# A two-layer attention and expert kernel: X first on the DMA queue, and a new order of the stages on every engine

## The chip, the cores and the metric

The kernel runs on the eight cores of one Trainium2 chip. The metric is the device time of one execution in microseconds (us), taken at the slowest core. The engines of a core are named as in the profile: PE is TensorE's matrix unit, DVE is VectorE, ACT is ScalarE, POOL is GpSimd, and SP is SyncE, which issues all DMAs here.

## What is computed

Four batches of 512 rows of width 128 go through two layers. Each layer normalises the rows, lets them attend to 32 context rows of their batch with 16 heads of width 8, and adds the result; then it normalises again, lets experts work on the rows, and adds that.

```python
x = x + tanh(g_xattn[0]) * attention(layernorm(x), ctx, ctx)           # 16 heads, 32 keys
x = x + tanh(g_ffn[0])   * expert_choice(layernorm(x))                 # 8 experts
x = x + tanh(g_xattn[1]) * attention(layernorm(x), ctx, ctx, mask)
x = x + tanh(g_ffn[1])   * top4_of_16_and_2_shared(layernorm(x))

# expert_choice: each expert takes the 256 of the 2048 rows with its highest softmax
Sm = softmax(xf @ Wr + br);  G, idx = top_k(Sm.T, 2048 // 8)
mid = silu(tokens @ Wu + bu); out = mid @ W_down + b_down
y = zeros.at[idx].add(G * out)
```

An expert of layer one chooses among all 2048 rows. So whether a row is chosen depends on the rows of all four batches.

## The kernel before

Each core owns 256 rows, two tiles of 128. To learn which of its rows the experts of layer one choose, every core computes layer one's attention and router for all four batches (sixteen tiles), and then only its own two tiles go through the experts and through layer two. No core waits for another.

**Order by hand.** Nothing loops at run time. Four strings (ORDER, L83 to L114) list the stages of PE, ACT, DVE and POOL one by one; an engine goes through its string strictly in order and waits on semaphores. SP issues its DMAs in the order of L383 to L407. A stage is written NAME:a:b. For most names b is the batch or, in layer two, the own tile. A product writes to one of eight PSUM banks (TP, PQ, SM0, SM1, ST0, ST1, PV, SU; `bank_uses`, L122), and each use of a bank waits until the use before it has been read (L302). Where the order of PE's stages changes, so do these waits.

**Start.** ID (L905) is a product of zeros that keeps PE at work; ID:0:10 is ten of them. X[0] comes in two halves (L383, L385), the weights in parts; EARLY (L384) holds the gates, the router, the key and the context weights. SC (ACT's L462 and DVE) and TH (L1352 to L1356) make tanh of the four gates: ACT takes an exponential, DVE does the rest.

**Layer one, attention, per batch b.** LS:0:b (DVE, L1054) takes row statistics, RS (ACT, L477) the deviation by a logarithm and an exponential, LA (DVE, L1081) the normalised rows XN. LN (PE L694, ACT L484) turns them, Q (PE L664, ACT's two copies L503) makes the queries. K and KW (PE L652, DVE L1340) are keys, KR, KH and C4 key blocks, V values (L684). SM:a:b (PE L706, DVE L1098) computes scores of tile a to find their maxima, NM and NT turn these, M0 (L1147) makes the mask rows. ST (PE L738, ACT L527) computes the scores and their exponentials, PV (L771) the sums and the weighted values, WG (DVE L1128) their product, O (PE L795) the projection together with the raw rows, with the router's logits beside it.

**Layer one, choosing.** LS:1, RS:1 are the statistics behind the attention. R0 (DVE, L1155) reads the logits out of bank PQ, which Q also uses; RM, RE, RP make probabilities; PX (DVE, L349) spreads them and TT (PE L829, ACT's copy TAB L594) turns them. PR, CM, RK, RT and PK count which own row beats which, CS and RL (DVE, L1217) compare with the other batches' rows, FL makes flags. F1 (PE, L866) adds them up in banks PQ and ST1, F2 (PE, L874) spreads the result, G0 (DVE, L1252) makes the gates. WQ, WR and, on POOL, CM, BO, WO and XB prepare weights.

**Layer one, experts of the own rows.** LA:1:0 and LN:1:0 normalise and turn them. UP0:0 to 11 (PE L879, ACT L556) are hidden products in banks ST0 and ST1, DN:0 to 7 (PE L888) the down products of the eight experts, BD (ACT L564, DVE L1260) combines them with the gates, and Z (PE L913) adds up the result.

**Layer two** does the same for two tiles: LS:2, RS:2, LA:2, LN:2 (L703), SM:4, NT:1, ST:1, PV:1, O:1, then LS:3 to LN:3, R1, GA, TG (gates), UP1, SG, DN1. V:1 makes its values, M1 its mask rows, WR:2 and WR:3 prepare weights for it. XT (PE L811, ACT L610) turns the rows that O:1 takes as second operand. XB:0 and XB:1 on DVE prepare the residual rows, FA ends the kernel, and SP sends the result out (L410).

Of the kernel before, what the change touches and what calls it, by code (L numbers as in the profile page):

```python
# [16 lines left out]
TB = S // 128  # L17
NT = B * TB
# [8 lines left out]
R1, EH, TOP1 = 16, 64, 4  # L27
# [25 lines left out]
for _n, _w in (("gates", 4), ("wr1", R1), ("ident", D), ("wr0", E0), ("cols", 6), ("col_scales", 4), ("headcol4", HC), ("headcol", H),  # L53
# [20 lines left out]
TP, PQ, SM0, SM1, ST0, ST1, PV, SU = range(8)  # L74
# [40 lines left out]


# [84 lines left out]
def build(nc, x, x_t, mask_t0, mask_t1, weights, w_up, w_down, w_up1, w_dn1, out):  # L201
# [15 lines left out]
    with ExitStack() as ctx:  # L217
        def sb(name, shape, dt=F32):
            return ctx.enter_context(nc.sbuf_tensor(name, shape, dt))
# [31 lines left out]
        KH = [sb("KH0", [128, B * HC * SK]), sb("KH1", [128, H * SK])]  # L251
        KW, KR = sb("KW", [128, H * SK]), sb("KR", [128, B + 1, H * SK], F32R)
# [21 lines left out]
        PG, sel, G0 = sb("PG", [128, OT, E0]), sb("sel", [128, OT, E0]), sb("G0", [128, OT, E0])  # L274
# [41 lines left out]
        x_rest_in = sem("x_rest_in")  # L316
# [57 lines left out]
        def _(sp):  # L374
            def weights_part(n):
                at = slice(W_PARTS[n], W_PARTS[n + 1])
                sp.dma_start(W[:, at], weights[:, at]).then_inc(w_in[n], 16)
# [1150 lines left out]
```

## Time and profile before

| | before |
|---|---|
| Median of 3 runs (lowest, highest) | 110.25 us (110.06, 110.29) |
| The profiled execution: its time | 110.54 us |
| its span on the slowest core, core 4 | 108.8 us |
| spans of the eight cores | 106.7 to 108.8 us |
| PE busy | 97.7 us (90%) |
| PE weight loads busy | 63.9 us (59%), beside PE |
| DVE busy | 78.7 us (72%) |
| ACT busy | 62.0 us (57%) |
| POOL busy | 11.6 us (11%) |
| DMA | 7.89 MB, most of it before 30 us |

The table is of core 4, from its first to its last instruction; the time of the execution lies 1.74 us above that span. In the profile a matmul's busy time includes waiting in PE's pipeline, so 90% doesn't say that PE works at its peak. The granted clock is what the chip allows TensorE; 1.000 is 2.4 GHz and the lower level is 1.2 GHz. The name of a stage doesn't stand in the profile; its line does.

### The profile page before, as it was taken

The page shows a single profiled execution, that of the slowest core. Times are in us where ns is not written, and L with a number is a line of the kernel's source. Part 1 is how long each engine was busy: PE and PEld are TensorE (multiplying, and loading weights), DVE is VectorE, ACT ScalarE, POOL GpSimd, SP SyncE. Part 2 cuts the span into 40 slices and gives each one's busy share as a digit, 9 for nine tenths or more (in the row PEclk, how much of TensorE's full clock was granted, in tenths as well). Part 3 has the DMA queues.
Part 4 walks back from the last instruction along what each step waited for, and adds up shares of the span by engine and source line. Part 5 has one row for each costly group of instructions (what it writes and reads, how often), then busy time and mean ns, then how long its engine had stood idle before and what let it go on. Part 6 is the DMA issues. An engine that isn't in the chain of part 4 may idle for free.

```text
span 108.8 us, 1899 instructions; the slowest of 8 cores (106.7 to 108.8 us)
## 1 busy us (share of the span) xinstructions
PE 97.7 (90%) x617; PEld 63.9 (59%) x617; DVE 78.7 (72%) x286; ACT 62.0 (57%) x136; POOL 11.6 (11%) x20
## 2 busy tenths in 40 slices
PE   6997978799899999979999899999795899689991
PEld 2243633338326567543772698888692686378890
DVE  5199989999998899689878467479497701887331
ACT  4024547470899967589935996960256226583500
POOL 3010008995000000040000000000000000000000
PEclk9999999999999999999999999999999669999999
DMA  2999999998210000000000000000000000000001
GB/s 58 195 260 224 335 309 285 359 356 264 95 47 34 3 0 0 6 0 0 0 3 0 0 6 0 0 0 0 0 0 0 6 0 0 0 3 0 6 13 35
DMA packets 3473, 7.89 MB, mean 73 GB/s; under 512 B 402, under 2 KB 1330, under 8 KB 3464
## 3 DMA queue, kind: packets, MB, share of 16 engines
q1 hardware_dynamic: 3464, 7.78, 24.2%
q8 instruction: 5, 0.08, 0.3%
q14 instruction: 4, 0.03, 0.1%
HBM read 7.65 MB, written 0.13 MB: 72 GB/s over the span
## 4 chain that ended last, share of the span: by engine, by line
PE 56%; DVE 16%; ACT 4%; issue 3%; DVEq 0%
PE bank L898 10%; PE bank L886 4%; PE bank L965 4%; PE bank L940 3%; PE bank L761 3%; PE bank L805 3%; PE bank L785 3%; PE bank L808 3%; DVE XN L1095 3%; PE bank L724 3%; PE bank L791 2%; DVE stats L1071 2%; DVE acc L1269 2%; PE bank L746 2%; PE bank L725 2%
## 5 line engine op out<-in xcount | busy, mean ns | idle before, releaser
L1103 DVE TENSOR_REDUCE mx<-bank 128x16 f32<-128x512 f32 x18 | 11.9, 681 | 1.4 <-PE bank L725 1.3
L898 PE MATMUL bank<-wdn,MID 128*128 128x256 f32 (+1 forms) x48 | 11.2, 382 | 0.0
L898 PEld LDWEIGHTS bank<-wdn,MID 128*128 128x128 f32 (+1 forms) x48 | 8.9, 190 | 1.2
L469 ACT ACT_TABLE_LOAD x7 | 9.0, 1283 | 0.1
L538 ACT ACTIVATE PT<-bank 128x512 f32<-128x512 f32 x16 | 8.3, 602 | 0.9 <-PE bank L751 0.9
L1133 DVE TENSOR_TENSOR AT<-bank,AT 128x512 f32<-128x512 f32 (+1 forms) x6 | 3.3, 556 | 7.3 <-ACT AT L554 7.2
L724 PE MATMUL bank<-KR,QR 128*128 128x512 f32 x16 | 8.1, 524 | 0.0
L481 ACT ACTIVATE log_var<-mv,eps 128x4 f32<-128x4 f32 (+1 forms) x12 | 3.6, 297 | 7.7 <-DVE mv L1074 7.5
L911 PE MATMUL bank<-idle 128*128 128x512 bf16 x18 | 6.9, 542 | 1.1 <-POOL idle L415 1.1
L1196 DVE SCALAR_TENSOR_TENSOR beats<-PRW,P,W 128x256 bf16<-128x256 f32 x16 | 7.4, 526 | 0.0
L886 PE MATMUL bank<-XT,wup 128*128 128x256 f32 (+1 forms) x24 | 7.1, 390 | 0.0
L725 PE MATMUL bank<-W,shift 128*128 128x512 bf16 x18 | 7.0, 390 | 0.0
L805 PE MATMUL bank<-W,XBT 128*128 128x136 f32 x32 | 6.4, 280 | 0.4 <-ACT TAB L596 0.4
L703 PE MATMUL bank<-W,XN 128*128 128x128 f32 x22 | 4.7, 291 | 2.2 <-DVE XN L1095 2.1
L428 POOL TENSOR_SCALAR XBT<-XBT,bo_col 128x512 f32<-128x512 f32 x4 | 6.4, 1611 | 0.2 <-POOL bo_col L437 0.2
L524 ACT ACTIVATE shift<-bank 32x512 bf16<-32x512 bf16 (+1 forms) x6 | 2.8, 472 | 6.3 <-PE bank L734 6.3
L1071 DVE BATCH_NORM_STATS2 stats<-bank 128x6 f32<-128x128 f32 x20 | 5.0, 289 | 1.8 <-PE bank L808 1.7
L808 PE MATMUL bank<-W,AT 128*128 128x136 f32 x32 | 6.3, 279 | 0.0
L1224 DVE TENSOR_SCALAR_CACHE_REDUCE unread<-TAB,cuts 128x512 bf16<-128x512 f32 (+1 forms) x8 | 5.2, 673 | 1.4 <-ACT TAB L596 1.3
L703 PEld LDWEIGHTS bank<-W,XN 128*128 128x128 f32 x22 | 2.8, 140 | 5.6 <-issue 3.9
L1095 DVE TENSOR_SCALAR XN<-X,mv,rstd 128x128 f32<-128x128 f32 x18 | 5.6, 369 | 0.3 <-ACT rstd L482 0.2
L805 PEld LDWEIGHTS bank<-W,XBT 128*128 128x128 f32 x32 | 5.1, 190 | 1.0 <-issue 0.8
(181 smaller groups left out, 210.9 us busy)
## 6 DMA issues: line engine op xcount, KB each, us to landing
XBT<-in_x_t SPq DMA_DIRECT2D x4, 256.0 KB, 12.5
wdn<-in_w_down SPq DMA_DIRECT2D x2, 512.0 KB
X<-in_x SPq DMA_DIRECT2D x3, 256.0 KB, 11.7
wup<-in_w_up SPq DMA_DIRECT2D x1, 682.0 KB, 9.5
W<-in_weights SPq DMA_DIRECT2D x1, 620.5 KB, 11.7
wdn<-in_w_dn SPq DMA_DIRECT2D x1, 576.0 KB, 21.0
wup<-in_w_up SPq DMA_DIRECT2D x1, 576.0 KB, 17.3
W<-in_weights SPq DMA_DIRECT2D x1, 456.0 KB, 12.6
```

The source lines that it names most:

```text
L469: act.preload_act_table_set(name)
L538: act.activation(PT[:, b % 2, c, :], bank[k][:], ACT.Exp).then_inc(read_out[k], 1)
L703: ins = pe.transpose(bank[k][:, 128 * j:128 * j + 128], rows, ident)
L724: pe.matmul(bank[k][:], rows, KR[:, at, :], start=True, stop=False)
L725: fill(k)(pe.matmul(bank[k][:], masks, w16("mask_rows"), start=False, stop=True))
L805: pe.matmul(o, XBT[:, S * b + 128 * j:S * b + 128 * j + 128], w("ident", E0), start=True, stop=False)
L808: ins = pe.matmul(o, AT[:, b % 2, t], w("wo0", E0), start=False, stop=True)
L886: fill(k)(pe.matmul(bank[k][0:fn, 0:OWN], wup[:, g, f0:f0 + fn], XT1[:, 0, :], start=True, stop=True))
L898: ins = pe.matmul(bank[k][:, 2 * D * (g % 2):2 * D * (g % 2) + 2 * D], MID[0:rows_in, NF * g + f, 128 * j:128 * j + 128], wdn[0:rows_in, f ...
L1095: dve.tensor_scalar(out_rows, rows, mv[:, t, 0:1], rstd[:, t:t + 1], ALU.subtract, ALU.mult)\
L1103: dve.tensor_reduce(mx[:, at, :], bank[k][:].rearrange("p (h k) -> p h k", h=H), AX_X, ALU.max)\
L1196: dve.scalar_tensor_tensor(beats[:, e, j, :], PRW[:, e, :], P0[:, j, e:e + 1], ties[:, j, :], ALU.subtract, ALU.is_lt).then_inc(beats_done, 1)
```

## The change

SP issues the second half of X[0] ahead of EARLY. On all four engines the stages stand in a new order. Which stages there are, and what each computes, stays as it was, except for the idle products: all sixteen of the start stand ahead of K now (2 and 14, before 10 and, behind K, 6), and ahead of LN:3 there are six where there were two. As the banks' waits follow PE's order, some uses of a bank now wait for other stages than before.

- DVE: LS:0:0 stands ahead of SC, TH and M0 near the start; R0:0:0 ahead of LS:0:3; M1 and WR:3 in layer two (M1 stood before SM:0:3); V:1 behind NM:1:1; PX and the beats CM earlier.
- PE: WR:0 between SM:1:0 and LN:0:1; DN:2 behind F1, DN:7 behind F2; WR:3 and V:1 around LN:2:0; both XT between SM:4:0 and SM:4:1; UP1, SG and DN1 in a new order.
- ACT: RS:0:3 behind Q:0:2; RT behind UP0:11; XT:0:1 ahead of the turned maxima of layer two.
- POOL: BO ahead of WO.

```diff
@@ -82,35 +82,35 @@
 
 ORDER = {
     "tensor": """
-        ID:0:10 K:0:0 ID:1:6 LN:0:0 Q:0:0 V:0:0 SM:0:0 SM:1:0 LN:0:1 SM:2:0 SM:3:0 Q:0:1 NT:0:0 ST:0:0 WR:0:0
-        WR:1:0 SM:0:1 PV:0:0 SM:1:1 LN:0:2 SM:2:1 SM:3:1 O:0:0 NT:0:1 ST:0:1 Q:0:2 LN:1:0 PV:0:1 LN:0:3 SM:0:2
-        SM:1:2 UP0:0:0 SM:2:2 Q:0:3 SM:3:2 WQ:1:0 UP0:1:0 SM:0:3 PR:0:0 SM:1:3 UP0:2:0 PR:1:0 SM:2:3 UP0:3:0
-        PR:2:0 NT:0:2 UP0:4:0 SM:3:3 O:0:1 ST:0:2 K:1:0 NT:0:3 TT:0:0 PV:0:2 PR:3:0 ST:0:3 O:0:2 RK:0:0 KW:1:0
-        PV:0:3 UP0:5:0 TT:0:1 RT:0:0 UP0:6:0 O:0:3 UP0:7:0 UP0:8:0 DN:0:0 TT:0:2 DN:1:0 DN:4:0 UP0:9:0 TT:0:3
-        UP0:10:0 UP0:11:0 DN:2:0 F1:0:0 DN:6:0 DN:3:0 WR:2:0 DN:7:0 DN:5:0 F2:0:0 Z:0:0 Z:1:0 V:1:0 LN:2:0
-        LN:2:1 SM:4:0 WR:3:0 XT:0:0 SM:4:1 NT:1:0 ST:1:0 NT:1:1 ST:1:1 XT:0:1 PV:1:0 PV:1:1 O:1:0 O:1:1
-        ID:11:2 LN:3:0 UP1:0:0 TG:0:0 UP1:1:0 LN:3:1 UP1:2:0 SG:1:0 SG:0:0 DN1:8:0 TG:0:1 UP1:0:1 UP1:1:1
-        DN1:4:0 SG:0:1 UP1:2:1 DN1:5:0 DN1:0:0 DN1:3:0 DN1:2:0 SG:1:1 DN1:6:0 DN1:1:0 DN1:8:1 DN1:7:0 DN1:3:1
-        DN1:1:1 DN1:0:1 DN1:2:1 DN1:6:1 DN1:4:1 DN1:5:1 DN1:7:1""",
+        ID:0:2 ID:1:14 K:0:0 LN:0:0 Q:0:0 V:0:0 SM:0:0 SM:1:0 WR:0:0 LN:0:1 SM:2:0 SM:3:0 Q:0:1 NT:0:0 ST:0:0
+        WR:1:0 SM:0:1 PV:0:0 SM:1:1 LN:0:2 SM:2:1 SM:3:1 O:0:0 NT:0:1 ST:0:1 LN:1:0 Q:0:2 PV:0:1 SM:0:2
+        UP0:0:0 LN:0:3 SM:1:2 UP0:1:0 SM:2:2 Q:0:3 SM:3:2 UP0:2:0 SM:0:3 PR:0:0 SM:1:3 UP0:3:0 PR:1:0 SM:2:3
+        UP0:4:0 PR:2:0 NT:0:2 SM:3:3 O:0:1 WQ:1:0 ST:0:2 K:1:0 NT:0:3 TT:0:0 PV:0:2 PR:3:0 ST:0:3 O:0:2 RK:0:0
+        KW:1:0 PV:0:3 TT:0:1 UP0:5:0 DN:0:0 O:0:3 DN:1:0 TT:0:2 RT:0:0 UP0:6:0 UP0:7:0 DN:4:0 TT:0:3 UP0:8:0
+        UP0:9:0 UP0:10:0 UP0:11:0 F1:0:0 DN:5:0 DN:2:0 DN:3:0 WR:2:0 DN:6:0 F2:0:0 DN:7:0 Z:0:0 Z:1:0 WR:3:0
+        LN:2:0 V:1:0 LN:2:1 SM:4:0 XT:0:0 XT:0:1 SM:4:1 NT:1:0 ST:1:0 NT:1:1 ST:1:1 PV:1:0 PV:1:1 O:1:0 O:1:1
+        ID:11:6 LN:3:0 UP1:1:0 TG:0:0 UP1:2:0 LN:3:1 SG:1:0 SG:0:0 DN1:8:0 UP1:0:0 UP1:1:1 TG:0:1 UP1:0:1
+        DN1:5:0 SG:0:1 SG:1:1 DN1:3:0 UP1:2:1 DN1:1:0 DN1:4:0 DN1:0:0 DN1:8:1 DN1:2:0 DN1:1:1 DN1:5:1 DN1:4:1
+        DN1:0:1 DN1:3:1 DN1:6:0 DN1:7:0 DN1:6:1 DN1:2:1 DN1:7:1""",
     "scalar": """
-        RS:0:0 LN:0:0 RS:0:1 Q:0:0 LN:0:1 Q:0:1 NT:0:0 ST:0:0 RS:0:2 PV:0:0 LN:0:2 NT:0:1 RS:1:0 ST:0:1 RS:0:3
-        LN:1:0 RE:0:0 Q:0:2 PV:0:1 LN:0:3 UP0:0:0 Q:0:3 UP0:1:0 PR:0:0 UP0:2:0 PR:1:0 PR:2:0 UP0:3:0 NT:0:2
-        UP0:4:0 RS:1:1 ST:0:2 TT:0:0 NT:0:3 WD:0:0 PV:0:2 PR:3:0 ST:0:3 RS:1:2 RK:0:0 RE:1:2 KW:1:0 PV:0:3
-        TT:0:1 UP0:5:0 UP0:6:0 RS:1:3 RT:0:0 RE:3:3 UP0:7:0 TT:0:2 UP0:8:0 UP0:9:0 TT:0:3 UP0:10:0 UP0:11:0
-        BD:0:0 BD:1:0 RS:2:0 RS:2:1 LN:2:0 LN:2:1 XT:0:0 NT:1:0 NT:1:1 ST:1:0 ST:1:1 XT:0:1 PV:1:0 PV:1:1
-        RS:3:0 R1:0:0 RS:3:1 LN:3:0 R1:0:1 UP1:0:0 LN:3:1 UP1:2:0 UP1:1:0 UP1:0:1 UP1:1:1 UP1:2:1""",
+        RS:0:0 LN:0:0 RS:0:1 Q:0:0 LN:0:1 Q:0:1 NT:0:0 ST:0:0 RS:0:2 PV:0:0 LN:0:2 NT:0:1 RS:1:0 ST:0:1 LN:1:0
+        Q:0:2 RS:0:3 RE:0:0 PV:0:1 LN:0:3 UP0:0:0 Q:0:3 UP0:1:0 PR:0:0 UP0:2:0 PR:1:0 UP0:3:0 UP0:4:0 PR:2:0
+        NT:0:2 WD:0:0 RS:1:1 ST:0:2 NT:0:3 TT:0:0 PV:0:2 PR:3:0 ST:0:3 RS:1:2 RK:0:0 RE:1:2 KW:1:0 PV:0:3
+        TT:0:1 UP0:5:0 RS:1:3 TT:0:2 RE:3:3 UP0:6:0 UP0:7:0 TT:0:3 UP0:8:0 UP0:9:0 UP0:10:0 UP0:11:0 RT:0:0
+        BD:0:0 BD:1:0 RS:2:0 RS:2:1 LN:2:0 LN:2:1 XT:0:0 XT:0:1 NT:1:0 NT:1:1 ST:1:0 ST:1:1 PV:1:0 PV:1:1
+        RS:3:0 R1:0:0 RS:3:1 LN:3:0 R1:0:1 UP1:2:0 UP1:1:0 LN:3:1 UP1:0:0 UP1:0:1 UP1:1:1 UP1:2:1""",
     "vector": """
-        SC:0:0 LS:0:0 C4:0:0 K:0:0 LA:0:0 LS:0:1 KH:0:0 KR:0:0 M0:0:0 LA:0:1 SM:0:0 SM:1:0 SM:2:0 SM:3:0
-        NM:0:0 TH:0:0 KR:0:1 M0:0:1 M0:0:2 V:0:0 WR:0:0 KR:0:3 LS:0:2 SM:0:1 LA:0:2 WR:1:0 SM:1:1 WG:0:0
-        SM:2:1 SM:3:1 NM:0:1 LS:1:0 LS:0:3 R0:0:0 LA:1:0 KR:0:2 RM:0:0 LA:0:3 RP:0:0 M0:0:3 SM:0:2 SM:1:2
-        WG:0:1 SM:2:2 WQ:1:0 PG:0:0 SM:3:2 NM:0:2 M1:0:0 SM:0:3 CM:0:0 SM:1:3 SM:2:3 SM:3:3 NM:0:3 LS:1:1
-        R0:0:1 K:1:0 PX:0:0 CM:1:0 CM:2:0 WG:0:2 CM:3:0 LS:1:2 R0:0:2 RM:1:2 RP:1:2 PK:0:0 PX:0:1 PX:0:2
-        CS:0:0 WG:0:3 LS:1:3 CS:0:1 R0:0:3 RM:3:3 RP:3:3 PX:0:3 CS:0:2 RL:0:0 CS:0:3 FL:0:0 PK:1:0 CS:1:0
-        CS:1:1 CS:1:2 CS:1:3 RL:1:0 FL:1:0 G0:0:0 BD:0:0 BD:1:0 LS:2:0 XB:0:0 LS:2:1 WR:2:0 LA:2:0 XB:1:0
-        LA:2:1 V:1:0 SM:4:0 WR:3:0 NM:1:0 SM:4:1 NM:1:1 WG:1:0 WG:1:1 LS:3:0 R1:0:0 LS:3:1 LA:3:0 R1:0:1
-        GA:0:0 LA:3:1 TG:0:0 GA:1:1 TG:0:1 SG:0:0 SG:1:0 SG:0:1 SG:1:1 FA:0:0 FA:1:0""",
+        LS:0:0 SC:0:0 C4:0:0 TH:0:0 LA:0:0 M0:0:0 K:0:0 LS:0:1 KR:0:0 LA:0:1 KH:0:0 SM:0:0 SM:1:0 WR:0:0
+        SM:2:0 SM:3:0 NM:0:0 KR:0:1 KR:0:2 V:0:0 WR:1:0 M0:0:1 M0:0:2 LS:0:2 SM:0:1 LA:0:2 SM:1:1 WG:0:0
+        SM:2:1 SM:3:1 NM:0:1 LS:1:0 M0:0:3 LA:1:0 R0:0:0 KR:0:3 LS:0:3 RM:0:0 LA:0:3 SM:0:2 SM:1:2 SM:2:2
+        RP:0:0 SM:3:2 SM:0:3 SM:1:3 PG:0:0 NM:0:2 WG:0:1 PX:0:0 CM:0:0 SM:2:3 SM:3:3 LS:1:1 NM:0:3 WQ:1:0
+        R0:0:1 K:1:0 CM:1:0 CM:2:0 WG:0:2 CM:3:0 LS:1:2 R0:0:2 RM:1:2 RP:1:2 PX:0:1 PK:0:0 CS:0:0 PX:0:2
+        WG:0:3 LS:1:3 R0:0:3 RM:3:3 RP:3:3 PX:0:3 CS:0:1 CS:0:2 CS:0:3 RL:0:0 FL:0:0 PK:1:0 CS:1:0 CS:1:1
+        CS:1:2 CS:1:3 RL:1:0 FL:1:0 G0:0:0 BD:0:0 BD:1:0 LS:2:0 M1:0:0 WR:2:0 LS:2:1 LA:2:0 XB:0:0 WR:3:0
+        LA:2:1 XB:1:0 SM:4:0 NM:1:0 SM:4:1 NM:1:1 V:1:0 WG:1:0 WG:1:1 LS:3:0 R1:0:0 LS:3:1 LA:3:0 R1:0:1
+        GA:0:0 LA:3:1 TG:0:0 GA:1:1 SG:1:0 SG:0:0 TG:0:1 SG:0:1 SG:1:1 FA:0:0 FA:1:0""",
     "gpsimd": """
-        CM:0:0 WO:0:0 BO:0:0 XB:0:0 XB:0:1 WO:1:0 XB:0:2 XB:0:3 KH:1:0""",
+        CM:0:0 BO:0:0 WO:0:0 XB:0:0 XB:0:1 WO:1:0 XB:0:2 XB:0:3 KH:1:0""",
 }
 
 
@@ -381,8 +381,8 @@
 
             half = TB // 2
             sp.dma_start(X[:, 0:half, :], x[0][:, 0:half, :]).then_inc(x_in[0], 16)
+            sp.dma_start(X[:, half:TB, :], x[0][:, half:TB, :]).then_inc(x_rest_in, 16)
             weights_part(EARLY)
-            sp.dma_start(X[:, half:TB, :], x[0][:, half:TB, :]).then_inc(x_rest_in, 16)
             weights_part(QUERIES)
             sp.dma_start(mask0[64:96, 0:S], mask_t0[0]).then_inc(mask_in[0], 16)
             sp.dma_start(X[:, TB:2 * TB, :], x[1]).then_inc(x_in[1], 16)
```

## Rows read from the trace of the kernel before

**Rows 1.** The page, granted TensorE clock in 40 slices, tenths of full speed:

```profile
PEclk9999999999999999999999999999999669999999
```

**Rows 2.** The cores: span and mean granted clock:

```profile
core 0: 107.2 us, clock 1.000
...
core 4: 108.8 us, clock 0.984
```

**Rows 3.** DMA issues of core 4: KB each, us from issue to landing:

```profile
X<-in_x SPq DMA_DIRECT2D x2, 128.0 KB, 3.5
...
W<-in_weights SPq DMA_DIRECT2D x1, 221.0 KB, 4.3
```

**Rows 4.** The view of line 385 on core 4, its transfer:

```profile
DMA to landing us min/median/max: 4.3/4.3/4.3
```

**Rows 5.** Timeline, core 4, first 8 us: start, us, operation [idle before, releaser]:

```profile
1.09 4.45 PE L911 MATMUL bank<-idle 128*128 128x512 bf16 x10 [1.09 <-POOL idle L415]
...
1.16 0.42 SPq L377 DMA_DIRECT2D W<-in_weights  x1
...
1.63 0.42 SPq L385 DMA_DIRECT2D X<-in_x  x1
...
5.44 0.21 ACT L462 ACTIVATE g_tanh<-W 128x4 f32<-128x4 f32 x1 [3.44 <-DMA W<-in_weights]
...
5.52 0.92 DVE L1071 BATCH_NORM_STATS2 stats<-X 128x6 f32<-128x128 f32 x4
...
6.95 0.30 ACT L481 ACTIVATE log_var<-mv,eps 128x4 f32<-128x4 f32 x1 [1.30 <-DVE mv L1074]
...
7.59 1.11 DVE L1095 TENSOR_SCALAR XN<-X,mv,rstd 128x128 f32<-128x128 f32 x4 [0.17 <-ACT rstd L482]
```

**Rows 6.** Timeline of DVE, core 4, 12 to 39 us:

```profile
12.59 1.28 DVE L1103 TENSOR_REDUCE mx<-bank 128x16 f32<-128x512 f32 x2
...
14.10 1.29 DVE L1103 TENSOR_REDUCE mx<-bank 128x16 f32<-128x512 f32 x2 [0.23 <-PE bank L725]
...
15.86 0.16 DVE L1354 TENSOR_SCALAR g_tanh<-g_tanh 128x4 f32<-128x4 f32 x1
...
22.05 1.61 DVE L1095 TENSOR_SCALAR XN<-X,mv,rstd 128x128 f32<-128x128 f32 x4
...
28.20 0.86 DVE L1071 BATCH_NORM_STATS2 stats<-X 128x6 f32<-128x128 f32 x4
...
29.40 0.22 DVE L1163 TENSOR_TENSOR LG<-bank,rstd 128x16 f32<-128x16 f32 x2
...
29.88 0.60 DVE L1095 TENSOR_SCALAR XN<-X,mv,rstd 128x128 f32<-128x128 f32 x2
...
38.67 0.28 DVE L1152 TENSOR_SCALAR shift<-mask 32x256 bf16<-32x256 int32 x1
```

**Rows 7.** Timeline of PE, core 4, 29 to 78 us:

```profile
29.69 1.10 PE L670 MATMUL bank<-XT,W 128*128 128x512 f32 x2 [0.29 <-DVE LG L1163]
...
47.88 0.63 PE L834 MATMUL bank<-W,PX 128*128 128x128 f32 x4 [0.60 <-DVE PX L354]
...
61.70 0.47 PE L805 MATMUL bank<-W,XBT 128*128 128x136 f32 x2 [0.45 <-ACT TAB L596]
...
63.65 1.02 PE L886 MATMUL bank<-XT,wup 128*128 128x256 f32 x4
...
71.94 0.17 PE L871 MATMUL bank<-flag,W 128*128 128x1 bf16 x1
...
77.49 0.17 PE L877 MATMUL bank<-flag,ones 128*128 128x8 bf16 x1
```

**Rows 8.** Timeline of DVE and ACT, core 4, 65 to 72 us:

```profile
65.58 0.26 DVE L1163 TENSOR_TENSOR LG<-bank,rstd 128x16 f32<-128x16 f32 x2 [0.18 <-ACT rstd L482]
...
70.47 0.84 ACT L561 ACTIVATE MID<-bank,W 128x256 f32<-128x256 f32 x2
```

**Rows 9.** Timeline of PE and ACT, core 4, 82 to 92 us:

```profile
82.71 0.30 PE L703 MATMUL bank<-W,XN 128*128 128x128 f32 x1 [0.88 <-DVE XN L1095]
...
90.98 0.27 ACT L610 ACTIVATE X2T<-bank 128x128 f32<-128x128 f32 x1
```

**Rows 10.** Timeline of PE, core 0, at the same product:

```profile
82.49 0.30 PE L703 MATMUL bank<-W,XN 128*128 128x128 f32 x1 [0.88 <-DVE XN L1095]
```

**Rows 11.** The page, costliest groups: count, busy us, mean ns of one, idle before:

```profile
L538 ACT ACTIVATE PT<-bank 128x512 f32<-128x512 f32 x16 | 8.3, 602 | 0.9 <-PE bank L751 0.9
```

## The prediction

> **What bounds the kernel now.** I read the page first, then the cores, then the profiled core's timeline engine by engine. The page's row of the granted clock [rows 1] shows full speed everywhere but in two slices, at 82 to 87 us. The view of the cores [rows 2] says what that is worth: core 0 never leaves full speed and spans 107.2 us, core 4 spans 108.8.
>
> The timeline of core 4 then falls into four stages. (a) To 5.44 us everything waits for the first part of the weights (EARLY) [rows 5]. (b) From there to 29.4 us VectorE (DVE) hardly rests, and TensorE (PE) waits for it; this ends when R0 of batch 0 reads out bank PQ and Q of batch 2 may start, at 29.69 [rows 6, 7]. (c) From 29.69 to 77.49 PE is nearly gapless; the last product there, F2, releases the gates [rows 7]. (d) Then comes layer two, a chain of short steps over three engines, in which PE waits and its clock falls [rows 1, 9].
>
> The measured time of this execution is 110.54 us, 1.74 beyond its span, and 0.29 above the median of the plain runs, 110.25. I sum changes on core 4 and take them off 110.25.
>
> **Start.** X's second half passes EARLY on SyncE's queue, nothing else moves there. EARLY (221 KB) is issued one place later (0.47 us, 1.16 to 1.63 [rows 5]) behind 128 KB more [rows 3]; it landed at 5.44, so I take 5.91, between 5.44 (the queue has room) and 6.0. Today what is issued second and third is the same bytes together, and the third landed at 1.63 + 4.3 = 5.93 [rows 4, 5]. The statistics now stand first on DVE and need X alone; they end before 6.0. What is left behind EARLY is the exponential of the gates (0.21) and the two of the deviation, which today take from 6.95 to 7.59 [rows 5]: 5.91 + 0.21 + 0.64 = 6.76. TH, moved here, puts three instructions (0.5 us [rows 6]) in front of LA on DVE, behind that same exponential; behind it queue LA and M0, and PE's first turn waits for LA. So LA starts at about 6.9 instead of 7.59.
>
> PE now runs all 16 idle products ahead of K. Ten of them took 4.45 us [rows 5], so all take up to 7.1 and end by 8.2, sooner where the clock rises in between. K and the first turn stand behind them. XN's last quarter comes no sooner than about 8.2, so 0 to 0.3 us is lost there, and I take 0, because DVE is late afterwards anyway.
>
> Between LA and the first maximum, 7.59 to 12.59 [rows 5, 6], DVE is full. It does the same afterwards and K's copy besides (0.3; today ahead of LA): 6.9 + 5.0 + 0.3 = **12.2**, a gain of 0.4.
>
> **From there to Q of batch 2**, 12.59 to 29.69 [rows 6, 7]. Taken from DVE's queue: TH's 0.5; a wait of 0.23 before the third maximum, which WR's copy now fills (it needs a short product that PE has done by then); LS of batch 3, 28.20 to 29.40, which goes behind R0 [rows 6]. Put in front of R0: M0 of batch 3 (under 0.56, twice M1's 0.28 [rows 6]; I take 0.45) and LA of layer one's tail (two tiles, 0.60 [rows 6]). The sum is 12.2 + 17.1 - 0.5 - 0.23 - 1.2 + 0.45 + 0.60 = 28.4, and 0.1 for bank SU, which LS of x1 will now wait for: **28.5, gain 1.2**.
>
> GpSimd's work moves forward too: with TH early, BO, WO and the first XB run at 7 to 14 us instead of after 16, beside KH and LA of batch 1. LA of batch 2 took 1.61 us beside GpSimd where it takes 1.11 alone [rows 5, 6]; the new collision costs 0 to 0.5, I take 0.2. The Trainium skill ("GPSIMD Engine Reference", its specification table) has GpSimd's SBUF interfaces shared with VectorE, with contention when a DVE instruction has two SBUF inputs. KH and the beats have two and LA one, so by that rule the whole 0.5 would be lost at KH, and the time would be 0.3 later; the row shows a loss even with one input.
>
> **From Q of batch 2 to F1 (71.94)** PE takes 42.25 us [rows 7]. Down product 2 (DN:2) goes behind F1: four DN and a small product lie between F1 and F2, 5.55 us, so one is 1.35. LN of layer one goes ahead of Q (0.2). Two waits go: 0.60 before TT of batch 0, because PX now stands long ahead of K's copy, and 0.45 before O of batch 3, because DN:0 covers the copy of the table [rows 7]. What is late next is O's own second operand, which is ready at about the same time.
>
> Three waits come. RS of batch 3 is put behind the two query copies on ScalarE (ACT), 0.6 each [rows 11]; LA, then LN of batch 3 queue behind it, and SM:0 and one UP0 cover part: 0.9. TT of batch 2 needs PQ read by R0 of batch 3, which comes 1.9 us after O's last product (63.65 and 65.58 [rows 7, 8]); only DN:1 (1.35) lies between now, and a table load stands on ACT's way: 0.8. F1 follows UP0:11 directly and shares bank ST1 with it; ACT's reads of the last two take 0.84 [rows 8], which DN:2 covers today: 0.7. Each could be 0 where the engine before is early. So F1 is at 28.5 + 42.25 - 1.35 - 0.2 - 0.6 - 0.45 + 2.4 = 70.55, or 68.15 without any new wait; the small waits of the score products, which SM:1:3's earlier place on DVE shortens, make me take **70.2**.
>
> F1 to F2 stays 5.55 (four DN, WR): 75.75 for 77.49 [rows 7], **gain 1.75**. DN:7 then runs under the gates' combination, which DVE sets, not PE. If DVE's flags were late F2 would hold up DN:7 and Z; they have a microsecond in hand today.
>
> **Layer two.** M1 (0.28) and WR move in between the statistics of its two tiles, so LA and LN come later by 0 to 0.3, I take 0.15; behind M1 wait WR's copy and LS of tile 1, and PE's WR:3 waits for that copy ahead of LN. XT of tile 1 leaves the chain at 90.98, where ACT copied it (0.27 [rows 9]) between exponentials: -0.25. Four more idle products end about when LN's input is ready, 0 to 0.2 late, I take 0; the new order of UP1, SG and DN1 keeps the same work, -0.3 to 0.3, I take 0.
>
> **The clock.** On core 4 LN:2:0 starts 0.22 us after core 0's [rows 9, 10], at the end the gap is 1.6 [rows 2]: the fall costs **1.38 us**. It falls to the 1.2 GHz level after a stretch in which PE waits again and again, first for 0.88 us [rows 9]. V (layer two's values) ran before that stretch; its products now stand inside it, after LN:2:0, with WR:3 before and XT of both tiles after. Core 0 does the same work today and doesn't fall, so a core is near the edge, and I forecast that the fall goes. The Trainium skill ("TensorE: Matmul & The Clock Gate", Part 1) says that the monitor runs freely and isn't started by the kernel. The trace agrees: equal programs fell on core 4 and not on core 0. By that rule some core of eight may still fall, and the slowest sets the time: this is the first rival.
>
> **Sum:** -1.75 + 0.2 + 0.15 - 0.25 - 1.38 = -3.03; 110.25 - 3.03 = **107.2 us**.
>
> **Rivals.** *The fall stays on one core.* The inserted products are short, and the waits themselves stay: 110.25 - 1.65 = 108.6. For it: six of eight cores fall now and one is enough. Against it: more work inside the stretch.
>
> *The selection chain decides, slower.* From O of batch 3 to F1 the steps R0, RE, table load, UP0:6 to 11 follow each other on ACT and DVE, while PE has one DN less to hide them. If the start's 1.2 is lost because X of batch 1 or its mask lands no sooner, and the waits at TT and F1 are 1.6 and 1.3 (double), F1 comes at 70.2 + 1.2 + 1.5 = 72.9, F2 at 78.45: slower by 1.0 with the fall kept, 111.1. It decides from the point where F1 is later than 71.94. Against it: DVE's share of that start is its own queue, not a transfer.
>
> *The order gains nothing.* Each gap closed reappears at the next bank, F2 stays at 77.5 and the fall stays: 110.2.
>
> **How the numbers follow.** The forecast has 0.47 (its own range 106.4 to 108.0, by the bounds above), the fall that stays 0.30, slower 0.13, nothing gained 0.10. Leaving out no more than 2 in 10, the range is 106.3 to 109.6. About 0.2% is what a measurement of this kernel can tell from no change. Of the third rival half lies within that and most of the rest is a small gain: faster 0.81, same 0.05, slower 0.14.
>
> **What would show it.** LA of batch 0 near 6.9; first maximum near 12.2; Q of batch 2 near 28.5; F1 near 70.2 with a wait for ACT before it; F2 near 75.8 and DN:7 behind it; the granted clock full at 80 to 90 us on all cores. Wrong would be: EARLY landing after 6.5, a gap over 1 us before TT of batch 2 or F1, or a core still at the half clock in layer two.

## The result, and the profile after

The changed kernel took 109.18 us in the median of 6 runs (108.48 to 109.90), the kernel before 110.29 beside it: ratio 0.989, 95% interval 0.986 to 0.992. The forecast was 107.2, its range 106.3 to 109.6. The median lies in the range and the sign is as forecast, but of the 3.0 us only 1.1 came. Counted here and below are executions at the usual rate, without those over 1.5% above the fastest of the same kernel, and as a fall of the clock can itself push an execution over that line, the shares of falls would shift a little with all executions counted (changed kernel 14 of 144 for 13 of 136, e5 33 of 88 for 19 of 64, e10 27 of 96 for 14 of 56, e15 3 of 48 for 1 of 40).

The granted clock of the core that was slowest this time, core 2, no longer falls (against [rows 1]), and the cores have drawn apart in another way (against [rows 2]):

```profile
PEclk9999999999999999999999999999999999999999
```

```profile
core 0: 106.8 us, clock 0.984
...
core 2: 107.0 us, clock 1.000
...
core 4: 105.3 us, clock 1.000
```

Core 4, on which the forecast was summed, went from 108.8 to 105.3, more than forecast. But core 2 is slowest now at full clock, and core 0 is the one that fell. The time is again about 1.8 us more than the span of the slowest core.

**Why core 2 is late** shows in its start. Timelines of ACT, then of DVE, on core 2, and then the same of core 4 (against [rows 5, 6]):

```profile
6.58 0.21 ACT L462 ACTIVATE g_tanh<-W 128x4 f32<-128x4 f32 x1 [4.58 <-DMA W<-in_weights]
...
7.72 1.11 DVE L1095 TENSOR_SCALAR XN<-X,mv,rstd 128x128 f32<-128x128 f32 x4
...
13.55 1.27 DVE L1103 TENSOR_REDUCE mx<-bank 128x16 f32<-128x512 f32 x2
```

```profile
5.09 0.21 ACT L462 ACTIVATE g_tanh<-W 128x4 f32<-128x4 f32 x1 [3.09 <-DMA W<-in_weights]
...
6.22 1.11 DVE L1095 TENSOR_SCALAR XN<-X,mv,rstd 128x128 f32<-128x128 f32 x4
...
11.78 1.28 DVE L1103 TENSOR_REDUCE mx<-bank 128x16 f32<-128x512 f32 x2
```

EARLY landed at 6.58 on the one and 5.09 on the other, and LA follows 1.1 us behind it on both. The 1.5 us have grown to 1.8 at the first maximum, as LA of batch 1 took 1.49 us on core 2 and 1.12 on core 4, and they are still there at Q of batch 2 (29.94 and 28.18) and at F2. Timeline of PE, core 2, then core 4 (against [rows 7]):

```profile
29.94 1.10 PE L670 MATMUL bank<-XT,W 128*128 128x512 f32 x2
...
77.18 0.17 PE L877 MATMUL bank<-flag,ones 128*128 128x8 bf16 x1
```

```profile
28.18 1.10 PE L670 MATMUL bank<-XT,W 128*128 128x512 f32 x2
...
45.67 0.66 PE L834 MATMUL bank<-W,PX 128*128 128x128 f32 x4 [0.17 <-DVE kcol L1340]
...
63.66 0.66 PE L834 MATMUL bank<-W,PX 128*128 128x128 f32 x4 [0.48 <-DVE LG L1163]
...
69.87 0.16 PE L871 MATMUL bank<-flag,W 128*128 128x1 bf16 x1 [0.61 <-ACT MID L561]
...
75.42 0.17 PE L877 MATMUL bank<-flag,ones 128*128 128x8 bf16 x1
...
80.79 0.30 PE L703 MATMUL bank<-W,XN 128*128 128x128 f32 x1 [0.37 <-DVE XN L1095]
```

The flags that these two products read, on DVE of core 4 (L1249), for F1 and for F2:

```profile
69.20 0.24 DVE L1249 TENSOR_SCALAR flag<-fit,beaten 128x9 bf16<-128x9 f32 x1
...
74.16 0.23 DVE L1249 TENSOR_SCALAR flag<-fit,room 128x9 bf16<-128x9 f32 x1
```

F1's flags are there at 69.20 + 0.24 = 69.44; F1 runs at 69.87, when ACT has read the last hidden product. F2's flags are there at 74.39, 1.0 us ahead of it. In the kernel before, the flags of F1 (71.94) were there at 71.75, only 0.19 us ahead of it; DVE of core 4 before:

```profile
71.51 0.24 DVE L1249 TENSOR_SCALAR flag<-fit,beaten 128x9 bf16<-128x9 f32 x1
```

In layer two a core that falls still pays where the forecast saw it (the eight score products of L761, core 0 and core 4, timeline of PE):

```profile
84.33 2.08 PE L761 MATMUL bank<-XT,KW 128*128 128x128 f32 x8
```

```profile
83.93 1.16 PE L761 MATMUL bank<-XT,KW 128*128 128x128 f32 x8
```

### The profile page after: what moved, and what is told of

Same layout as the page of the kernel before. It is cut to its first block, busy times and chain, and to the rows that moved or that the text cites. A ratio compares the mean times of both kernels' runs of the same rounds, so it can differ in the third digit from the quotient of the medians.

```text
span 107.0 us, 1901 instructions; the slowest of 8 cores (105.3 to 107.0 us)
## 1 busy us (share of the span) xinstructions
PE 95.7 (89%) x615; PEld 63.5 (59%) x621; DVE 78.9 (74%) x286; ACT 61.8 (58%) x136; POOL 12.1 (11%) x20
## 4 chain that ended last, share of the span: by engine, by line
PE 58%; DVE 10%; ACT 6%; issue 3%; another core or an unknown queue 1%; DVEq 0%
PE bank L898 6%; PE bank L940 4%; PE bank L965 4%; PE bank L785 4%; PE bank L805 3%; PE bank L808 3%; PE bank L886 3%; PE bank L746 3%; PE bank L724 3%; PE bank L791 3%; PE bank L751 2%; PE bank L761 2%; DVE acc L1269 2%; ACT MID L561 2%; PE bank L725 2%
## 5 line engine op out<-in xcount | busy, mean ns | idle before, releaser
L428 POOL TENSOR_SCALAR XBT<-XBT,bo_col 128x512 f32<-128x512 f32 x4 | 6.6, 1656 | 5.7 <-DMA XBT<-in_x_t 5.7
L725 PE MATMUL bank<-W,shift 128*128 128x512 bf16 x16 | 6.2, 390 | 0.0
L724 PEld LDWEIGHTS bank<-KR,QR 128*128 128x128 f32 x16 | 3.0, 188 | 4.6 <-issue 3.0
L785 PE MATMUL bank<-PT,VB 128*32 128x512 f32 (+1 forms) x48 | 5.5, 497 | 0.2 <-ACT PT L531 0.2
L911 PEld LDWEIGHTS bank<-idle 128*128 128x128 bf16 x22 | 2.7, 126 | 5.0 <-issue 3.2
## 6 DMA issues: line engine op xcount, KB each, us to landing
W<-in_weights SPq DMA_DIRECT2D x1, 456.0 KB, 11.8
```

What stands on the lines that cost most here:

```text
L724: pe.matmul(bank[k][:], rows, KR[:, at, :], start=True, stop=False)
L725: fill(k)(pe.matmul(bank[k][:], masks, w16("mask_rows"), start=False, stop=True))
L785: ins = pe.matmul(bank[kv][32 * c:32 * c + 32, 0:n], values, rows, start=True, stop=True, tile_position=(0, 32 * c))
L911: pe.matmul(bank[k][:], idle[:, 0:128], idle[:], start=True, stop=True)
```

## The experiments

Sixteen kernels ran, in four groups, each group on one chip with the kernel before beside it. The record of an execution has eight spans and eight mean clocks. From these come three numbers: **falls** (cores whose mean granted clock is below 0.995, of all cores in the executions counted), the **typical** core (median span of cores that kept the clock), and the **late** core (the slowest of those in an execution, median over the executions).

| kernel | chip | ratio (95%) | falls | typical | late |
|---|---|---|---|---|---|
| before, beside e1 to e4 | 1 | 1 | 66/168 | 107.0 | 107.3 |
| e1 before | 1 | 1.001 (0.999, 1.004) | 38/80 | 107.1 | 107.3 |
| changed, first result | - | 0.989 (0.986, 0.992) | 8/48 | 106.0 | 106.8 |
| e2 changed | 1 | 0.986 (0.983, 0.990) | 2/40 | 105.8 | 106.8 |
| e3 changed, no swap | 1 | 0.986 (0.983, 0.989) | 2/48 | 106.2 | 106.8 |
| e4 before, swap alone | 1 | 1.007 (1.003, 1.010) | 28/72 | 107.5 | 108.1 |
| before, beside e5 to e8 | 6 | 1 | 73/144 | 107.0 | 107.2 |
| e5 changed, V, WR:3, XT back | 6 | 0.990 (0.985, 0.994) | 19/64 | 106.1 | 106.8 |
| e6 before, V, WR:3, XT inside | 6 | 0.994 (0.990, 0.997) | 3/96 | 107.1 | 107.5 |
| e7 changed, LA free of EARLY | 6 | 0.983 (0.979, 0.987) | 3/48 | 105.7 | 106.2 |
| e8 changed, 4 idle products | 6 | 0.987 (0.983, 0.991) | 1/48 | 106.1 | 107.0 |
| before, beside e9 to e12 | 7 | 1 | 44/88 | 107.3 | 107.7 |
| e9 e7 and e8 together | 7 | 0.980 (0.975, 0.985) | 0/48 | 106.0 | 106.6 |
| e10 F2 late | 7 | 0.999 (0.994, 1.004) | 14/56 | 107.6 | 108.5 |
| e11 F2 earlier | 7 | 0.988 (0.981, 0.995) | 0/32 | 106.6 | 107.8 |
| e12 idle products back | 7 | 0.989 (0.984, 0.994) | 7/48 | 106.1 | 107.3 |
| before, beside e13 to e16 | 13 | 1 | 35/80 | 107.0 | 107.3 |
| e13 changed | 13 | 0.986 (0.983, 0.989) | 3/48 | 105.9 | 107.0 |
| e14 as e7 | 13 | 0.984 (0.981, 0.986) | 5/40 | 105.6 | 106.1 |
| e15 as e9 | 13 | 0.979 (0.975, 0.983) | 1/40 | 105.6 | 106.1 |
| e16 e15, other fill | 13 | 0.982 (0.980, 0.984) | 0/32 | 106.2 | 106.8 |

**e1 and e2, both kernels for single cores.** No edit.

> The kernel before, unchanged, for the spans and clocks of single cores. Theory A (the late core decides: EARLY's landing and the fall of the clock differ from core to core, and the time is that of the unluckiest core): about 6 of 8 cores fall in every execution, so that the slowest core nearly always has fallen, the time is within 0.3 us of 110.25 each time, and the starts differ little (first maximum within 0.7 us over the cores). Theory B (the fall belongs to certain cores): cores 0 and 6 never fall, the other six always.

> The changed kernel, unchanged, for the spans and clocks of single cores. Theory A: 0 to 3 cores fall in most executions, other ones each time; EARLY lands 4.6 to 6.8 us, the first maximum of a core follows it, and the slowest core is either one that fell or the one whose EARLY came last; spread of core spans without a fall about 1.5 to 2 us, time 108.4 to 109.9. Theory B: core 0 falls each time and core 2 is always the late one.

In e1 each of the eight cores fell between 3 and 6 times in 10 executions, so the fall belongs to no core (theory B is out; in the changed kernel core 0 fell in 3 of 17 executions). The times of e1 spread from 110.07 to 111.58, more than the 0.3 expected. The share, 0.45 over the executions of before that stand beside the others, is under the 6 of 8 that I had from one profile; but the slowest core had fallen in every single one of them. In the changed kernel (first result, e2, e13) 13 of 136 fell, some core in 9 of 17 executions.

**e3 and e4, the swap of the two transfers.** e3 takes it back in the changed kernel, as below; e4 is the opposite edit on the kernel before.

```diff
-            sp.dma_start(X[:, half:TB, :], x[0][:, half:TB, :]).then_inc(x_rest_in, 16)
             weights_part(EARLY)
+            sp.dma_start(X[:, half:TB, :], x[0][:, half:TB, :]).then_inc(x_rest_in, 16)
```

> The changed kernel with EARLY ahead of X's second half, as before. Theory A: EARLY lands at 4.0 to 5.5 again, X's second half at about 5.9; the normalisation LA of batch 0 starts at 7.2 to 7.7 on all cores (6.2 to 7.7 in the changed kernel), so the mean core is 0.6 later, but the slowest core is not: time within 0.4 us of the changed kernel. Theory C (the swap is what gains): every core 0.7 later or more, the slowest too, time 109.9 or above.

> The kernel before with the swap of the two transfers alone. Theory A: EARLY lands 4.6 to 6.6, the statistics still stand behind it on VectorE, so LA starts 2.15 us behind it, at 6.8 to 8.7; part is made up before the first maximum, and the slowest core is 0.3 to 1.1 us later: 110.5 to 111.3. Theory C: the swap helps by itself, 109.9 or less.

Theory A holds and C falls. With the new order the swap gives a typical core 0.4 us (105.8 for 106.2) and the late core nothing (106.8 for both), so the time stays. With the old order it costs 0.8 us on the late core. Two of the eight cores profiled (5 and 7) show a further price; the page's clock, and PE's timeline, of core 5 of e4:

```profile
PEclk9999599999999999999999999999999999999999
```

```profile
1.08 3.71 PE L911 MATMUL bank<-idle 128*128 128x512 bf16 x10 [1.08 <-POOL idle L415]
5.89 0.49 PE L655 MATMUL bank<-W 128*128 128x128 f32 x2 [1.10 <-DMA W<-in_weights]
```

Ten idle products were over 1.1 us before EARLY came, and the clock was at its lower level from about 10.6 us to 14.1. The first maximum came at 14.33 there and at 14.29 on core 7, but at 12.91 on core 1, whose EARLY landed alike (5.81; 5.87 on core 5): a price of 1.4 us.

**e5 and e6, the short products of layer two.** e6 is the opposite edit on the kernel before. In both, ACT's XT and DVE's V and WR:3 move along; of e5 the PE part:

```diff
-... Z:0:0 Z:1:0 WR:3:0 LN:2:0 V:1:0 LN:2:1 SM:4:0 XT:0:0 XT:0:1 SM:4:1 NT:1:0 ST:1:0 NT:1:1 ST:1:1 PV:1:0 ...
+... Z:0:0 Z:1:0 V:1:0 LN:2:0 LN:2:1 SM:4:0 WR:3:0 XT:0:0 SM:4:1 NT:1:0 ST:1:0 NT:1:1 ST:1:1 XT:0:1 PV:1:0 ...
```

> The changed kernel with V, WR:3 and both XT of layer two back at their places of before (V ahead of LN, WR:3 and the first XT behind SM:4:0, the second XT behind ST). Theory A (short products inside the waiting stretch keep the clock up): the share of cores that fall in an execution goes from about 1 in 9 back to 3 or 4 in 10, a core that doesn't fall spans the same within 0.3 us, time 109.6 to 110.0. Theory D (what changed the clock is when layer two starts, or the order before it): the share stays under 0.15 and the time at 108.9.

> The kernel before with V, WR:3 and both XT at the places of the changed kernel, nothing else. Theory A: the share of cores that fall goes from 0.39 to 0.15 or less, cores that don't fall span 107.0 as before; the time is 109.1 where none falls on a late core, 109.3 to 109.8 in the median. Theory D: share 0.39, time 110.4.

Theory D falls. Taken back in the changed kernel, the share of falls goes from 0.10 to 0.30, not quite to 0.45; put into the old kernel, the same moves take it from 0.51 to 0.03, and they alone gain 0.6%. Typical cores span the same within 0.3 us either way. So the moves keep the clock up by where they stand, not by time that they save. Which of them does it, V, WR:3 or XT, was not tested.

**e7 and e8, two cures for two causes.** e7 takes EARLY out of LA's way; e8 is four more idle products in waits of layer two.

```diff
-        LS:0:0 SC:0:0 C4:0:0 TH:0:0 LA:0:0 M0:0:0 K:0:0 ...
+        LS:0:0 LA:0:0 SC:0:0 C4:0:0 TH:0:0 M0:0:0 K:0:0 ...
...
-            act.wait_ge(w_in[EARLY], 16)
-            act.activation(g_tanh[:], w("gates"), ACT.Exp, scale=2.0).then_inc(gate_exps, 1)
...
                 act.activation(rstd[:, at], log_var[:, at], ACT.Exp, scale=-0.5).then_inc(rstd_done[(a, b)], 1)
+                if (a, b) == (0, 0):
+                    act.wait_ge(w_in[EARLY], 16)
+                    act.activation(g_tanh[:], w("gates"), ACT.Exp, scale=2.0).then_inc(gate_exps, 1)
```

```diff
-... Z:1:0 WR:3:0 LN:2:0 V:1:0 LN:2:1 SM:4:0 XT:0:0 XT:0:1 SM:4:1 NT:1:0 ...
+... Z:1:0 ID:12:1 WR:3:0 ID:2:1 LN:2:0 V:1:0 LN:2:1 SM:4:0 XT:0:0 XT:0:1 SM:4:1 ID:13:2 NT:1:0 ...
```

> The changed kernel with the exponential of the gates behind the first deviation on ScalarE, and the normalisation LA of batch 0 ahead of SC, C4 and TH on VectorE, so that LA waits for X alone. Theory A (the core whose EARLY lands last decides): LA starts at 5.4 to 5.9 on all cores, the first maximum at 12.2 to 12.6 on all (11.8 to 13.6 in the changed kernel), the spans of cores without a fall draw together to 105.6 to 106.4, and the slowest of them is 0.6 us earlier: 108.0 to 108.4 in the median. Rival E (what is late is not LA but what stands behind it, the mask, X of batch 1 or PE): the first maximum spreads as before, time 108.6 to 109.2.

> The changed kernel with four more idle products in layer two, where PE waits: one ahead of WR:3, one ahead of LN:2:0, two ahead of the turned maxima. Theory A: no core falls, or 1 in 40; cores span the same within 0.15 us (the products lie in waits of 0.37 to 0.49); the time loses its slow tail and is 108.5 to 108.8 in the median. Theory D: share of falls still about 0.1, and 0.2 to 0.4 us lost to the added products.

In e7 LA starts at 5.3 to 5.8 on all cores, though EARLY lands at 5.1 to 6.6; the first maximum is at 11.7 to 12.7 for 11.8 to 13.6, and the late core 0.6 us earlier; the median, 108.47, is just above the range expected. LA of batch 1 took no more than 1.22 us on any core, for up to 1.49 in the changed kernel, so part of the gain may be that GpSimd's work now misses it; the two were not parted. What is late next is there as well; DVE of core 0, then of core 1 (lines stand one lower in this kernel):

```profile
5.79 1.12 DVE L1096 TENSOR_SCALAR XN<-X,mv,rstd 128x128 f32<-128x128 f32 x4 [0.76 <-ACT rstd L480]
...
8.28 0.42 DVE L1153 TENSOR_SCALAR shift<-mask 32x512 bf16<-32x512 int32 x1 [0.46 <-DMA mask<-in_mask_t]
```

```profile
8.73 0.87 DVE L1072 BATCH_NORM_STATS2 stats<-X 128x6 f32<-128x128 f32 x4 [0.54 <-DMA X<-in_x]
```

In e8 one core of 48 fell, and the added products cost nothing: from F2 to LN:2:0 it takes 5.37 us as without them, and from there to LN:3 10.74 us for 10.72 (core 0 of e8, core 4 of the changed kernel). The median (108.9 for the 108.5 to 108.8 expected) gained nothing either, as the late core (107.0) sets it.

**e9, both cures.** No further edit.

> The changed kernel with both edits: LA of batch 0 free of EARLY (e7) and four more idle products in layer two (e8). Theory A (two independent causes, a late EARLY and a core that still falls): slowest core without a fall 106.2 as in e7, 0 or 1 of 48 cores fall, no time above 108.7, median 108.1 to 108.3. Theory D (the fall isn't ruled by products in the stretch): 1 core in 10 still falls and the median stays 108.5 or above.

No core fell, and the ratio, 0.980, is the best up to here. One execution reached 109.07 without a fall, against the 108.7 that I had set: the late core isn't cured altogether. In the profile of e9 the slowest core, core 0 (106.7), is the only one whose LA of batch 1 took 1.49 us; on the others it took 1.11 to 1.22.

**e10 and e11, the place of F2.**

```diff
-... WR:2:0 DN:6:0 F2:0:0 DN:7:0 Z:0:0 ...
+... WR:2:0 DN:6:0 DN:7:0 F2:0:0 Z:0:0 ...     (e10)
+... WR:2:0 F2:0:0 DN:6:0 DN:7:0 Z:0:0 ...     (e11)
```

> The changed kernel with F2 behind DN:7 instead of ahead of it. Theory F (one down product less ahead of F2 is what this part of the order gains, 1.35 us, and the combination of the gates hides DN:7 afterwards): F2 1.35 later on every core, layer two 1.2 later, time 109.9 to 110.2. Rival G (F2 isn't what layer two waits for, but DN:7 and the combination behind it): layer two and the time within 0.3 us of the changed kernel.

> The changed kernel with F2 ahead of DN:6 too. VectorE's second flags are ready 1.0 us ahead of F2 today (74.39 and 75.42 on core 4). Theory F: F2 comes 1.0 earlier, as early as the flags, and layer two 0.3 to 0.8 earlier, the rest being given back because tile 1's combination then waits for DN:6 and DN:7; time 108.1 to 108.6. Rival G: layer two not earlier at all, or later.

Behind DN:7 (e10), F2 stands 6.85 us behind F1 for 5.55, and LN:2:0 comes 1.3 later. Falls rise to 14 in 56; DN:7 too may have stood in a stretch of waits, but that was not tested. Ahead of DN:6 (e11), F2 comes 1.0 earlier and waits for its flags, but LN:2:0 is 0.2 later, counted from F1, because VectorE's combination waits for the down products, and the times (109.6 in the median) are far from the 108.1 to 108.6 expected. PE, then DVE, of core 4 of e11:

```profile
70.89 0.16 PE L871 MATMUL bank<-flag,W 128*128 128x1 bf16 x1 [0.61 <-ACT MID L561]
...
75.48 0.18 PE L877 MATMUL bank<-flag,ones 128*128 128x8 bf16 x1 [0.27 <-DVE flag L1249]
```

```profile
78.40 0.35 DVE L1267 TENSOR_SCALAR acc<-bank,G 128x128 f32<-128x128 f32 x1 [0.77 <-PE bank L898]
```

So one down product behind F2 is right and two are too many: theory F holds for the first and rival G for the second.

**e12, the idle products.**

```diff
-        ID:0:2 ID:1:14 K:0:0 LN:0:0 ...  ID:11:6 LN:3:0 ...
+        ID:0:10 K:0:0 ID:1:6 LN:0:0 ...  ID:11:2 LN:3:0 ...
```

> The changed kernel with the idle products as before: ten ahead of K, six behind it, two ahead of LN:3. The prediction put 0 on both changes of them. Theory A: first maximum and LN:3 within 0.1 us, time within 0.3 us of the changed kernel. Rival H (sixteen ahead of K hold K up on cores whose EARLY lands early): first maximum 0.2 to 0.4 earlier on cores with EARLY under 5.3, the slowest core unchanged; and with two products ahead of LN:3 the clock may fall there at 90 us.

Neither. On cores whose EARLY came early it changes nothing, and LN:3 comes 0.06 us sooner. But where it came at 6.4 to 7.0, PE ran out of products ahead of K; on two of those three cores the clock fell, at 7.2 and 7.6 us. On all three the first maximum came at 13.7 to 14.3, but most of that is EARLY itself: it is 6.89 to 7.55 us behind EARLY's landing, and 6.97 on core 2 of the changed kernel. So the fall is shown here and a price of it isn't. PE of core 7:

```profile
1.08 3.64 PE L911 MATMUL bank<-idle 128*128 128x512 bf16 x10 [1.08 <-POOL idle L415]
7.05 0.70 PE L655 MATMUL bank<-W 128*128 128x128 f32 x2 [2.33 <-DMA W<-in_weights]
7.55 2.77 PE L911 MATMUL bank<-idle 128*128 128x512 bf16 x6
```

The profiles of all kernels together say when the clock falls in the first 20 us: on 4 of 16 cores with the swap and ten idle products ahead of K (e4, e12), on none of 24 with ten and no swap (before, e1, e6), and on 1 of 104 with sixteen. The one is core 6 of e14, at 10.7 us, though its EARLY came at 5.39.

**e13 to e16, the two causes side by side on one chip.** e13 to e15 are e2, e7 and e9 again; e16 fills e15's waits of DVE:

```diff
-        LS:0:0 LA:0:0 SC:0:0 C4:0:0 TH:0:0 M0:0:0 K:0:0 LS:0:1 KR:0:0 LA:0:1 KH:0:0 SM:0:0 ...
+        LS:0:0 LA:0:0 SC:0:0 C4:0:0 TH:0:0 K:0:0 KR:0:0 M0:0:0 LS:0:1 KH:0:0 LA:0:1 SM:0:0 ...
```

> The changed kernel, beside the next three on one chip. Theory A puts what is missing of the forecast on two causes: the late start of one core in eight (slowest core without a fall 0.9 us above the typical one) and a core that falls in about half of the executions. Expected: ratio to the kernel before 0.985 to 0.989, typical core without a fall 105.9, slowest of them 106.8, share of falls 0.05 to 0.15.

> LA of batch 0 free of EARLY (as e7), on the same chip as e13. Theory A: the slowest core without a fall 0.4 to 0.7 below that of e13 and the typical one 0.1 to 0.3 below; share of falls as in e13; median 0.3 to 0.6 below e13. Theory I (e7 was a better chip, not a better kernel): slowest core without a fall as in e13.

> With the four idle products in layer two as well (as e9). Theory A: no more than 1 of 48 cores falls, slowest core without a fall within 0.2 of e14, and the highest time is 0.5 or more below the highest of e14; median 108.0 to 108.4. Theory I: nothing apart from e14.

> e15 with VectorE's stages ahead of the first maximum in the order K, KR, M0, LS:0:1, KH, LA:0:1 instead of M0, K, LS:0:1, KR, LA:0:1, KH, so that KR and M0 stand ahead of the wait for batch 1's rows and KH behind it, where LA waits for the deviation. Theory A, one step on (with LA free, the mask and X of batch 1 are late: VectorE waited 0.46 us for the mask on core 0 and 0.54 for X on core 1 of e7): first maximum 0.2 to 0.6 earlier on such cores and the same on others, slowest core without a fall 0.2 to 0.4 below e15, median 107.8 to 108.2. Rival J: PE's keys or first scores are late instead, or GpSimd's collision moves, nothing gained.

Theory I falls. LA's freedom takes 0.9 us off the late core (107.0 to 106.1), but in e14 a core fell in 4 of 5 executions (in the profiled one at the start) and was then the slowest, so the ratio moves little (0.986 to 0.984). With the idle products as well it is 0.979; the intervals of neighbours overlap. The fall of the share is clearer than that of the time: with the four added products (e8, e9, e15) 2 of 136 cores fell, without them (changed kernel, e7, e14) 21 of 224. e15's highest time lies 0.08 below e14's, for the 0.5 expected. So far as these runs go, neither cure gives its whole gain alone, because the slowest of eight cores has either ailment. e15's cores:

```profile
core 0: 105.8 us, clock 1.000
core 1: 106.6 us, clock 1.000
...
core 3: 105.5 us, clock 1.000
```

e16 is rival J: the waits for mask and rows go, but LA of batch 1 now runs where it takes 1.86 us instead of 1.12 (core 2, DVE), and the late core is 0.7 us slower than e15's:

```profile
11.14 1.86 DVE L1096 TENSOR_SCALAR XN<-X,mv,rstd 128x128 f32<-128x128 f32 x4
```

GpSimd's first XB (L428) runs beside it, from 11.35 us on; that this is the cause was not tested apart. Nor is it the whole: core 2's first maximum (12.56) is no later than that of most other cores of e16, and core 2 falls behind after it (Q of batch 2 at 29.73, the others 28.67 to 29.26). e15 beats both kernels: 2.1% under before, for 1.4% of the changed kernel on the same chip.

## Why the prediction was right in part and wrong in size

**The step that failed** is the frame: "I sum changes on core 4 and take them off 110.25." One core's sum is the kernel's only if the same core stays the slowest. The forecast stands for a span of 107.2 - 1.8 = 105.4. A typical core took 106.0, the late one 106.8, and the median of the slowest, with falls, 107.4: steps of 0.6, 0.8 and 0.6, which make the 2.0 us missing. From the latest of the eight cores to the latest, F2 moved from 77.49 to 77.18: 0.3 us for the 1.75 summed. Two of the signs of being wrong that the prediction named were there: EARLY after 6.5 (6.58 on core 2), and a core at the half clock in layer two (core 0).

**The start.** I took EARLY at 5.91, between 5.44 and 6.0, from one core. In the mean of the eight it came 0.51 us later (5.02 to 5.53), as I had it (0.47), but it came at 4.66 to 6.58. The price behind it was right: on core 2 LA by my terms is at 6.58 + 0.21 + 0.64 = 7.43, and TH's wait added 0.3. What I missed is what took up the scatter. LA stood 2.1 us behind EARLY in the old order too, and started at 6.07 to 7.59; but cores with an early EARLY then waited for the rows of batch 1, 0.83 us on core 6, and the first maximum lay within 11.99 and 12.60. DVE of core 6 before:

```profile
6.07 1.12 DVE L1095 TENSOR_SCALAR XN<-X,mv,rstd 128x128 f32<-128x128 f32 x4 [0.17 <-ACT rstd L482]
...
8.02 0.87 DVE L1071 BATCH_NORM_STATS2 stats<-X 128x6 f32<-128x128 f32 x4 [0.83 <-DMA X<-in_x]
...
11.99 1.28 DVE L1103 TENSOR_REDUCE mx<-bank 128x16 f32<-128x512 f32 x2
```

In the changed kernel core 2's EARLY is past what that wait takes up (its statistics of batch 1 start at 9.58, without a wait), and the first maximum spreads from 11.78 to 13.55. Q of batch 2 then spreads over 1.76 us (28.18 to 29.94), before over 0.77 (28.92 to 29.69). Core 4 was the latest of the eight there before: my 28.5 is 1.2 from its 29.69, but 0.8 from their mean, and the mean moved by 0.35 (29.34 to 28.99), the latest core by -0.25 (29.69 to 29.94).

**The idle products** were put at 0. Where EARLY came late, ten of them were over ahead of it and the clock fell on 4 of 16 cores (e4, e12); with sixteen it did so on 1 of 104. The price of such a fall at the first maximum was 1.4 us in e4 and isn't seen in e12. I had looked only at whether they held K up.

**From Q of batch 2 to F2** I had 41.7 and 5.55 us, 47.25 in all; measured are 28.18 to 75.42, 47.24. The sum was right and its terms were not. The waits at TT and F1 came (0.48 and 0.61 for 0.8 and 0.7), the one for batch 3's turn (0.9) didn't, and more was lost ahead of F1 than I had: from TT of batch 0 to F1 it takes 24.20 us, with one down product less, against 24.06 before. The flags that F1 reads were 0.19 us ahead of it before and are 0.43 ahead now, so a shorter PE queue could buy no more than that there. From R0 of batch 3 to those flags DVE takes 5.93 us before (65.58 to 71.51) and 5.77 now (63.43 to 69.20): this chain is my second rival's mechanism, at work without its price. The 1.35 at F2 are real (e10), but only hold what F1 didn't give.

**Layer two** took 27.60 us from F2 to the last copy of the results (L1415) on core 4 (75.42 to 103.02), and 27.65 on core 0 before (77.27 to 104.92), which had not fallen: -0.05 for the -0.1 summed. XT's -0.25 isn't there, the later order of the up products gave 0.3.

**The clock.** "I forecast that the fall goes" was right in direction and in cause (e5, e6), and so was the price: fallen cores of the kernel before span 108.4 in the median, 1.3 more than typical ones (107.1), for my 1.38. The place I misread: the two slices of [rows 1] are 84 to 90 us, not 82 to 87, and on core 4 the clock was low from 85.3 to 88.7. It went from 0.45 of the cores to 0.10, not to none; with eight cores that leaves one in half of the executions. That was my first rival, at 0.30: fall and no fall are no alternatives of a kernel, but of each core in each execution. The Trainium skill ("TensorE: Matmul & The Clock Gate", Part 1) has a freely running monitor; the trace agrees, with every core falling in some executions of e1 and none in all.

**GpSimd beside VectorE.** I took 0.2. LA of batch 1 took 1.49 on core 2 and 1.12 on core 4, so the loss is 0 to 0.4 by core. It adds to the late core: the slowest core that kept its clock had such an LA in the profiles of the first result (core 2), of e2 (core 3) and of e13 (core 4, 1.50), and on the last EARLY had come at 5.60, so that a late EARLY isn't the only cause. What GpSimd costs by itself was not run. The Trainium skill ("GPSIMD Engine Reference", specification table) names contention with VectorE instructions in a 2-port perf mode beside those with two SBUF inputs. My reading took only the second kind and put the loss at KH: here the one-input LA lost, and the two-input KH behind it took 0.68 us on core 2 and 0.69 on core 4.

## What to carry to other kernels

Where the time is that of the slowest of several cores, work out a change for the distribution: which waits differ from core to core (landing times, the clock), and whether the new order absorbs that scatter or passes it on. Where two ailments each strike some core, the time may show little of one cure before the other is there too. And work that looks idle can hold the clock over a wait: ask what stands in its place on the core whose transfer is late.

## What was not expected of the hardware

The same 221 KB, issued at the same place of the same program, landed up to 1.9 us apart on eight cores (4.66 to 6.58), and up to 1.5 apart at its old place (3.96 to 5.44). Whether a core's clock fell was decided in each execution anew: 38 times in 80 for one and the same kernel, on all eight cores (in the two profiles of that kernel, before and e1, always in layer two); and moving a few short products in among the waits, which left a typical core's span the same within 0.1 us (107.0 and 107.1), changed that share from 0.51 to 0.03.
